# Projection stage of a fused attention and gated-FFN kernel: order of the row blocks, the x loads and the q stores

## The edit

The pairs run in a list `PAIRS`: blocks 0 and 1 in turns (four pairs of block 0, four of block 1, then each q tile for both), then block 2, the short block 4, block 3. Block 1's x gets a buffer of its own, and so does block 2's, while block 3 takes block 0's; the short block has its own x and staging tiles. On the load queue all eight x chunks of blocks 0 and 1 are asked for before the pairs, with table 0 after the first four and table 1 behind them; `wk` is asked for after the first variance is known, and fewer weights before the pairs. q is stored in two halves of four tiles. The casts of the down weights are spread out, the last into the main stage, where the waits for q and k become waits for the last q store alone. All transposed chunks from chunk 4 on are normalised and evicted on ScalarE in plain order.

```diff
-ORDER = [*range(12), 17, 12, 13, 14, 15, 18, 19, 16, 20, 21, 22, 23, 24]
-SLOT = dict(zip(range(4, NCK), [2, 4, 6, 8, 10, 12, 14, 15, 17, 19, 20, 22, 23, 25, 26, 28, 29, 31, 32, 34, 35]))
+PAIRS = [(0, p) for p in range(4)] + [(1, p) for p in range(4)]
+PAIRS += [(tb, p) for p in range(4, 9) for tb in (0, 1)]
+PAIRS += [(tb, p) for tb in (2, 4, 3) for p in range(9)]
+IDX = {pair: pp for pp, pair in enumerate(PAIRS)}
+ORDER = [*range(12), 16, 17, 18, 19, 12, 13, 14, 15, 20, 21, 22, 23, 24]
+SLOT = dict(zip(range(4, NCK), [0, 1, 2, 3, 6, 7, 9, 10, 12, 13, 15, 16, 19, 21, 23, 25, 26, 36, 38, 40, 42]))
...
+VALUES_AT = {16: 0, 18: 1, 26: 2, 35: 4, 44: 3}
+VALUE_ORDER = list(VALUES_AT.values())
+EVICT_V_AFTER = {14: 0, 15: 1, 19: 2, 20: 4}
+STORE_Q_AT = {10: (0, 0), 11: (1, 0), 18: (0, 1), 19: (1, 1), 24: (2, 0), 28: (2, 1), 33: (4, 0), 37: (4, 1), 42: (3, 0)}
+CAST_WD_AT = {7: 0, 12: 1, 17: 2, 22: 3, 27: 4, 31: 5, 35: 6}
...
-STATS_AT = {SLOT[i] - 4: i for i in range(5, NCK)}
-SHIFT_AT = {p + 1: i for p, i in STATS_AT.items()}
-XT_AT = {p: i for i, p in SLOT.items()}
-LOADX_AT = {max(SLOT[i] - 8, 0): i for i in range(7, NCK)}
+def by_step(f, items):
...
+XT_AT = by_step(lambda i: SLOT[i], range(4, NCK))
+STATS_AT = by_step(lambda i: max(SLOT[i] - 3, 1), range(6, NCK))
+SHIFT_AT = by_step(lambda i: max(SLOT[i] - 2, 2), range(6, NCK))
+LOADX_AT = by_step(lambda i: max(SLOT[i - 4] - 1, 0), range(8, NCK))
...
+        def cast_wd(e, ct):
+            e.dma_start(out=scr_wd[ct * 128:(ct + 1) * 128, :],
+                        in_=wd_i[ct * 128:(ct + 1) * 128, :]).then_inc(s_pd[ct], 16)
         def load_q(e, b):
-            e.wait_ge(s_qs[min(b // 4, NTB - 1)], 16 * 2)
+            for part in range(2):
+                e.wait_ge(s_qs[min(b // 4, NTB - 1)][part], 16 * 2)
...
             rst = [[sb1(f"rst{i}{h}", [128, 4, NPS, 128], BF16) for h in range(2)] for i in range(2)]
+            rst += [rst[0], rst[1], [sb1(f"rst4{h}", [128, 1, NPS, 128], BF16) for h in range(2)]]
...
             xa_tm = [sb1(f"xa_tm{i}", [128, E], BF16) for i in range(2)]
-            xna_fm = [sb1(f"xna_fm{i}", [128, 8, 512], BF16) for i in range(2)]
+            xna_fm = [sb1(f"xna_fm{i}", [128, 8, 512], BF16) for i in range(3)]
+            xna_fm += [xna_fm[0], sb1("xna_fm4", [128, 8, 128], BF16)]
...
                     e.dma_start(out=ident_sb[:], in_=iden).then_inc(s_iden, 16)
-                    e.dma_start(out=wk_sb[:].rearrange("p k n -> p (k n)"), in_=wk_f).then_inc(s_wk, 16)
...
                     e.wait_ge(s_const, 1)
-                    for i in range(5):
-                        rsqrt(i)
-                        if i in (1, 3, 4):
-                            load_wq(i // 2 if i < 4 else 2)
...
+                    rsqrt(0)
+                    e.dma_start(out=wk_sb[:].rearrange("p k n -> p (k n)"), in_=wk_f).then_inc(s_wk, 16)
+                    rsqrt(1)
+                    rsqrt(2)
+                    load_wq(0)
+                    rsqrt(3)
+                    load_wq(1)
+                    rsqrt(4)
+                    rsqrt(5)
                     for pp in range(NPP):
-                        tb, p = divmod(pp, 9)
+                        tb, p = PAIRS[pp]
                         t0, tn = TB[tb]
-                        if pp in STATS_AT:
-                            rsqrt(STATS_AT[pp])
-                        if pp < NPS - 3:
-                            load_wq(pp + 3)
+                        for i in STATS_AT.get(pp, []):
+                            rsqrt(i)
+                        if pp % 2 == 0 and pp // 2 + 2 < NPS:
+                            load_wq(pp // 2 + 2)
...
                             e.dma_start(out=wv_sb[:].rearrange("p k n -> p (k n)"), in_=wv_f).then_inc(s_wv, 16)
-                        if 10 <= pp < 34 and pp % 3 == 1:
-                            ct = (pp - 10) // 3
-                            e.dma_start(out=scr_wd[ct * 128:(ct + 1) * 128, :],
-                                        in_=wd_i[ct * 128:(ct + 1) * 128, :]).then_inc(s_pd[ct], 16)
-                        if pp in (27, 30, 33):
-                            m = (pp - 27) // 3
...
+                        if pp in CAST_WD_AT:
+                            cast_wd(e, CAST_WD_AT[pp])
+                        if pp in (39, 41, 43):
+                            m = (pp - 39) // 2
...
-                    def store_q(tb):
+                    def store_q(tb, part):
                         b0, n = TB[tb][0] // 128, TB[tb][1] // 128
-                        e.wait_ge(s_q1, 9 * tb + 9)
-                        e.wait_ge(s_q2, 9 * tb + 9)
+                        e.wait_ge(s_q1, IDX[tb, 4 * part + 4] + 1)
+                        e.wait_ge(s_q2, IDX[tb, 4 * part + 4] + 1)
                         for half in range(2):
-                            e.dma_start(out=scr_q[b0:b0 + n, half].rearrange("j r x -> r j x"),
-                                        in_=rst[tb % 2][half][:, 0:n].rearrange("r j a t -> r j (a t)")
-                                        ).then_inc(s_qs[tb], 16)
+                            e.dma_start(out=scr_q[b0:b0 + n, half].rearrange("j r (a t) -> r j a t", t=128)
+                                        [:, :, 4 * part:4 * part + 4],
+                                        in_=rst[tb][half][:, 0:n, 4 * part:4 * part + 4, :]).then_inc(s_qs[tb][part], 16)
                     def copy_k(part, t0, t1, last):
-                        e.wait_ge(s_q1, 9 * last + 1)
-                        e.wait_ge(s_q2, 9 * last + 1)
+                        e.wait_ge(s_q1, last + 1)
+                        e.wait_ge(s_q2, last + 1)
...
                         load_x(i)
-                        if i == 1:
-                            load_tab(0)
+                    load_tab(0)
+                    for i in range(4, 8):
+                        load_x(i)
+                    load_tab(1)
...
                     e.dma_start(out=lv_sb[:], in_=lvec).then_inc(s_lv, 16)
-                    for i in range(4, 7):
-                        load_x(i)
                     for pp in range(NPP):
-                        if pp in LOADX_AT:
-                            load_x(LOADX_AT[pp])
-                        if pp in (4, 11, 17, 18):
-                            load_tab({4: 1, 11: 2, 17: 3, 18: 4}[pp])
-                        if pp % 9 == 2 and pp >= 9:
-                            store_q(pp // 9 - 1)
-                        if pp == 16:
+                        for i in LOADX_AT.get(pp, []):
+                            load_x(i)
+                        if pp in (9, 11, 22):
+                            load_tab({9: 2, 11: 4, 22: 3}[pp])
+                        if pp in STORE_Q_AT:
+                            store_q(*STORE_Q_AT[pp])
+                        if pp == 21:
+                            copy_k(0, 0, 1536, IDX[2, 0])
+                        if pp == 23:
...
                                 load_q(e, b)
-                        if pp == 31:
-                            copy_k(0, 0, 2048, 3)
-                    copy_k(1, 2048, AW, 4)
-                    store_q(NTB - 1)
+                        if pp == 39:
+                            copy_k(1, 1536, AW, IDX[3, 0])
+                    for i in range(2):
+                        e.wait_ge(s_kc[i], 16 * 8)
+                        for tb in (2, 4):
+                            e.wait_ge(s_qs[tb][i], 16 * 2)
+                    store_q(3, 1)
...
-                    def pair(tb, p):
-                        pp = 9 * tb + p
+                    def pair(pp):
+                        tb, p = PAIRS[pp]
                         tn = TB[tb][1]
-                        if tb == 0:
-                            e.wait_ge(s_wks if p == 0 else s_wq[p - 1], 1 if p == 0 else 16)
+                        if p == 0:
+                            e.wait_ge(s_axv, NEED[tb])
+                        if pp == 0:
+                            e.wait_ge(s_wks, 1)
+                        elif tb == 0:
+                            e.wait_ge(s_wq[p - 1], 16)
...
                         transposes(i)
-                    for tb in range(NTB):
-                        e.wait_ge(s_axv, NEED[tb])
-                        for p in range(9):
-                            pair(tb, p)
-                            if 9 * tb + p in XT_AT:
-                                transposes(XT_AT[9 * tb + p])
-                        values(tb)
-                        if tb == 0:
+                    for pp in range(NPP):
+                        pair(pp)
+                        for i in XT_AT.get(pp, []):
+                            transposes(i)
+                        if pp in VALUES_AT:
+                            values(VALUES_AT[pp])
+                        if pp == 16:
...
                     stats(4)
+                    stats(5)
                     shift(4)
+                    shift(5)
                     for pp in range(NPP):
-                        tb, p = divmod(pp, 9)
```

(139 more changed lines are left out.)

## The computation

```python
xn = _layernorm(x)                       # x: [2, 16384, 1024] f32
s  = attn(xn)                            # differential window attention
g  = silu(ffn(xn))                       # int32 weights * 1/127, hidden 3072
return x + s * g
# attn: q1,q2 = x@Wq1, x@Wq2 (16 heads of 64); k1,k2,v = x@Wk1, x@Wk2, x@Wv (2 groups); rope on q, k
#   lam = clip(exp(lq1@lk1) - exp(lq2@lk2) + 0.8, 0.1, 0.9); windows of 256 keys, step 128
#   a = softmax(q1 k1^T / 8) v - lam * softmax(q2 k2^T / 8) v, cut to the first L rows; a @ Wout + bout
# ffn:  (silu(x @ w_gate^T) * (x @ w_up^T)) @ w_down^T
```

## The kernel as it stood

| | us |
|---|---|
| median of 3 runs (range) | 1624.58 (1495.98 to 1697.74) |
| profiled execution, its own time | 1508.73 |
| its span (slowest core, core 2) | 1507.2 |
| spans of the 8 cores | 1488.9 to 1507.2 |
| TensorE matmul busy | 1439.3 (95%) |
| VectorE / ScalarE / GpSimd busy | 973.4 / 811.8 / 749.9 |
| mean granted TensorE clock, core 1 / core 2 | 0.993 / 0.975 |
| DMA moved | 225.95 MB, mean 150 GB/s |

### Its profile

One profiled execution on the slowest core, in us unless ns is written; L12 is line 12 of the kernel. 1 busy time (PEld: TensorE's weight loads), 2 busy tenths in 40 slices (PEclk: granted clock), 3 DMA queues, 4 the chain that ended last, 5 costly groups with the idle time before them and its releaser, 6 DMA issues.

```text
span 1507.2 us, 27786 instructions; the slowest of 8 cores (1488.9 to 1507.2 us)
## 1 busy us (share of the span) xinstructions
PE 1439.3 (95%) x7505; PEld 627.8 (42%) x7650; DVE 973.4 (65%) x1805; ACT 811.8 (54%) x2494; POOL 749.9 (50%) x688
## 2 busy tenths in 40 slices
PE   3999989999989899999999999999999999999998
PEld 1444454444433334444444444444444444444443
DVE  4767757777766657777765457777654577777221
ACT  1223227777766665666654456666544466666100
POOL 2766744555546565445444544544444554554211
PEclk9878889999999999999999999999999999999999
DMA  7778855887648776545557954453588664442533
GB/s 183 162 191 176 203 175 121 161 188 174 162 107 197 188 162 161 117 90 117 121 146 210 250 145 102 106 117 89 136 231 204 178 137 106 103 105 61 178 112 127
DMA packets 202970, 225.95 MB, mean 150 GB/s; under 512 B 146497, under 2 KB 146754, under 8 KB 202562
## 3 DMA queue, kind: packets, MB, share of 16 engines
q1 hardware_dynamic: 196306, 198.18, 49.8%
q0 software_dynamic: 6512, 25.99, 11.1%
HBM read 177.15 MB, written 44.56 MB: 147 GB/s over the span
## 4 chain that ended last, share of the span: by engine, by line
PE 69%; DVE 5%; issue 4%; ACT 3%; POOL 2%; DMA 1%; SPq 1%; DVEq 0%; POOLq 0%; ACTq 0%
PE ps_f L886 19%; PE ps_f L857 18%; PE ps_f L866 18%; PE ps_m L933 6%; PE ps_s L827 4%; DVE negm L964 3%; POOL p_sb L699 2%; PE ps_m L919 2%; ACT p_sb L1054 2%; DMA dT_sb<-d_sb 1%; ACT tnh L1091 1%; DVE u_sb L997 1%; PE ps_m L903 1%; SPq L763 0%; ACT xn_tm L1083 0%
## 5 line engine op out<-in xcount | busy, mean ns | idle before, releaser
L1054 ACT ACTIVATE p_sb<-ps_s,negm 128x256 bf16<-128x256 f32 x1024 | 475.3, 473 | 291.2 <-DVE negm L964 289.2
L699 POOL TENSOR_TENSOR p_sb<-p_sb,rl 128x1024 bf16<-128x1024 bf16 x256 | 479.0, 1892 | 19.3 <-POOL rl L693 1.3
L857 PE MATMUL ps_f<-xn_fm,wgut 128*128 128x512 bf16 x1471 | 355.9, 381 | 7.8 <-issue 4.5
L866 PE MATMUL ps_f<-xn_fm,wgut 128*128 128x512 bf16 x1517 | 362.4, 380 | 1.0
L964 DVE TENSOR_REDUCE negm<-ps_s 128x2 f32<-128x512 f32 x512 | 327.9, 682 | 37.5 <-PE ps_s L827 37.1
L886 PE MATMUL ps_f<-h_sb,wd_sb 128*128 128x512 bf16 x1504 | 343.4, 380 | 2.6 <-issue 1.1
L1091 ACT ACTIVATE tnh<-ps_f,zbias 128x512 f32<-128x512 f32 x256 | 175.3, 685 | 173.2 <-PE ps_f L886 172.0
L693 POOL TENSOR_TENSOR rl<-rz,lamc 128x8 f32<-128x8 f32 x128 | 26.5, 207 | 486.2 <-DVE rz L971 486.2
L997 DVE SCALAR_TENSOR_TENSOR u_sb<-tnh,ps_f 128x512 bf16<-128x512 f32 x192 | 132.0, 687 | 162.8 <-ACT tnh L1091 162.8
L866 PEld LDWEIGHTS ps_f<-xn_fm,wgut 128*128 128x128 bf16 x1536 | 150.6, 98 | 182.1 <-issue 1.6
L886 PEld LDWEIGHTS ps_f<-h_sb,wd_sb 128*128 128x128 bf16 x1536 | 145.2, 98 | 181.1 <-issue 16.1
(11 more groups left out here) (77 smaller groups left out, 890.4 us busy)
## 6 DMA issues: line engine op xcount, KB each, us to landing
wgut<-scr_gu SPq DMA_DIRECT2D x72, 512.0 KB, 3.7
wd_sb<-scr_wd SPq DMA_DIRECT2D x43, 768.0 KB, 5.8
xw<-x_res SPq DMA_DIRECT2D x64, 256.0 KB, 4.3
out<-xw SPq DMA_DIRECT2D x64, 256.0 KB, 3.2
wgut<-wgu_i POOLq DMA_DIRECT2D x24, 512.0 KB, 8.0
scr_gu<-wgut SPq DMA_DIRECT2D x24, 512.0 KB, 5.5
xc<-x_ffn SPq DMA_DIRECT2D x24, 512.0 KB, 3.8
xa_f<-x_attn SPq DMA_DIRECT2D x17, 512.0 KB, 8.3
```

What stands on the lines that cost most here:

```text
L699: e.tensor_tensor(p4, p4, rl[:, (u // 2) % 4, i:i + 4].unsqueeze(2).to_broadcast([128, 4, 256]), ALU.mult).then_inc(s_sc, 1)
L857: ins = e.matmul(ps_f[gate_use(i) % 3][:], wgut[w % NWB][:, k, :], half_of(xn_fm[:, k, :], hf), start=(k == 0), stop=(k == 7))
L866: ins = e.matmul(ps_f[(gate_use(i) + 1) % 3][:], wgut[w % NWB][:, 8 + k, :], half_of(xn_fm[:, k, :], hf), start=(k == 0), stop=(k == 7))
L1054: ins = e.activation(p_sb[u % 4][:, h, p, :], ps_s[(2 * u + h) % 3][:, p, :], AF.Exp, bias=negm[:, u % 4, i:i + 1], scale=1.0, accum_out=z ...
```

## Measured

New time over old: 0.9944, so faster.

The kernel after took 1492.14 us (median of 6 runs) against 1498.49 us of the kernel before (6 runs beside it); the ratio is 0.9944, 95% interval 0.9918 to 0.9971, some 8 us faster. In some executions the cores of one die have a lower clock, and those take longer (up to 1697.74 us before, 1734.61 us after); the ratio is of the others. The profiled execution took 1490.83 us, with cores from 1480.9 to 1489.3 us.

What follows compares the result with a forecast made beforehand. TensorE bounds the projections (first 205 us or so) except in a few gaps; 3 and about 8 us make 11 on core 1, 6 to 10 by the slowest core, from 1,496 to 1,509 to 1,491 us, 8 in 10 between 1,476 and 1,511.

Steps and rivals of the forecast that it cites:

- less than 1%: Whole kernel: 6 to 10 us gained, as the slowest core counts; within 2% was given 0.84.
- 8 of its 11 us: Projections, core like core 1: 3 us from the start, about 8 from two blocks in turns, 11 in all.
- the casts pushed towards the end: Slower side: later casts delay the main stage's first tiles; with block 1's late x, 20 us lost.
- the long rotation wait: Core 1, projections: TensorE's 5.8 us wait for rotation temporaries on VectorE; turns should remove most of it.
- about 8 together: Projections, core 1: blocks in turns remove the 3.6 us x wait and most of the 5.8 us rotation wait.
- the 3.6 us wait for block 1's x: Core 1: TensorE's wait for an x tile of the next block; turns bring it in earlier, so it should go.
- The start: First x tiles: moving the wk load, x rows and tables leaves less sharing of the DMA; 3 us off 21.8.
- The 21.8 us wait for the first x tiles: Core 1, up to 215 us: TensorE's waits for the first normalised x tiles; 3 us were to come off.
- the three stretches: Core 1: slices not full of TensorE work, 60 to 70, 130 to 160 and 195 to 205 us, said to hold the waits.
- The short block and the end: Short block keeps its latency-bound pairs; at the end a full pair must drain before the main stage; nothing counted.
- Core 2 as the measure: Slowest core, TensorE busy 136.05 of 140 us: at most 4 us of gaps, 2 or 3 at start; 6 to 10 overall.
- The way to the slower side: Block 1's x tiles late behind wk, tables and wq, main stage's first tiles delayed: 20 us lost; over 2% slower 0.08.

## Afterwards

### Why the prediction was right in time and wrong in the cause

The time, 1,491 us forecast and 1492.14 measured, and "less than 1%" held: the ratio is 0.9944 (0.9918 to 0.9971). The terms behind it did not, so that the total came out is luck: the sum gave 8 of its 11 us to a part that brought nothing, and nothing to the part that brought most.

**The main cause is a part that the sum left out: the spacing of the down-weight casts**, the transfers that GpSimd issues to turn int weights into bf16 in DRAM. The prediction named them only on the slower side, as "the casts pushed towards the end". Spreading the casts alone, in the kernel before, gave 0.9931 (0.9909 to 0.9954); issuing them as before, in the kernel after, gave 1.0004 (0.9980 to 1.0028). The mechanism: the casts and the load queue's x rows are in flight at the same time. With a cast every 11 to 13 us a load of 512 KB took 12.4 us (median, 23.0 at most, core 1), with one every 19 to 22 us 6.7 (11.3 at most). With the casts alone spread, x loads issued from 100 to 152 us with a cast in flight took 10.8 us and the others 4.4 (medians, eight cores); in the kernel before all 59 were issued with one in flight, at 12.6 us. In the kernel after, which stores q in halves, the two differ less, 9.0 and 7.5. A late chunk holds VectorE, whose statistics stand in order ahead of a rotation (7.47 us), and through the rotation TensorE (5.77 us, core 1 of the kernel before). The Trainium skill, "DMA: Bandwidth & Descriptors", section "Issuing engines are not separate DMA queues", says that transfers started by different engines run on the same 16 DMA engines and interleave; the medians above agree.

**The step that failed: the long rotation wait was put down to the blocks' order.** The prediction took the 5.8 us wait of TensorE for the rotation as something that two blocks in turns (pairs of block 0 and of block 1 in alternation) would end, "about 8 together" with the 3.6 us wait for block 1's x. TensorE's row named VectorE as releaser; what VectorE itself waited for was a late x load. With the turns undone in the kernel after, it kept all its gain, 0.9914 (0.9889 to 0.9940), and the main stage began 3.9 us sooner in its profile. The 3.6 us wait ahead of block 1 fell to 1.6 us in the kernel after, but without the turns it went altogether, on all cores: so the turns aren't needed for that either. The earlier places of the transposes of block 1's chunks, which both kernels have, are the likely reason; no run parts them. They have a price in both: TensorE now stands ahead of its second pair until block 1's first chunk is normalised, 3.95 us on core 1 with the turns and 2.64 without.

**The start was mis-sized downwards.** Three microseconds were forecast for x rows first and `wk` after the first variance; done alone it was worth 0.9969 (0.9952 to 0.9987), about 4.6 us, with the first pair 7 us sooner. In the kernel after only 1.7 us of lead are left by the end of block 2. (The 21.8 us wait for the first x tiles lies in the first 25 us, in none of the three stretches where the prediction placed the waits; its sum doesn't use that.)

**The short block and the end:** counting nothing was right. With the short block last the kernel measured 0.9929 (0.9907 to 0.9951), no different from the change. The block cost 12.6 us before and 12.8 after, the handover to the main stage 3.8 and 4.6.

**Core 2 as the measure:** the smaller figure, 6 to 10 us, was drawn from a core with a mean granted clock of 0.80, on which the terms named (4 of gaps, 2 or 3 at the start) give 7 at most. The measured gain of some 8 us lies inside, but not for that reason: the kernel after has 0.96 or more on all cores there, and the six cores without the lower clock in the kernel before gained 10.7 us in the mean of their spans.

**The way to the slower side** (late x for block 1 and late weights for the main stage, 1,520 us) came true in part: the 3.95 us wait, and VectorE's wait of 5.25 us for an x load at 101 us (core 1), after which TensorE stood 2.1 us ahead of block 2. The cast moved into the main stage cost nothing that shows.

The kernel before, with the start and the casts alone, reached 0.9911 (0.9877 to 0.9944). Neither the turns, nor the two-part stores (alone 1.0028, 1.0000 to 1.0056), nor the place of the short block is needed for the outcome. Left open: what the turns cost in time, as the intervals overlap, and which of the casts matters. The one moved to the main stage was issued at 173 us in the kernel before, after the long wait had ended (149.5 us), so it isn't behind that wait; whether it brings some of the rest was not tried. Nor was the spacing parted from the first casts' earlier start.

### What to carry to other kernels

When a compute engine's long wait ends with another engine, ask what that engine waited for, back to the transfer, before giving the wait to a part of the change. Background transfers that nothing waits for (weight casts, stores) belong in the sum: space them by what the stage's own loads need, since here a load that took twice as long stopped VectorE, and TensorE behind it. A deeper queue of loads didn't help here, where the transfers themselves were behind: with six buffers for four the wait came later, by three pairs on core 1, and the ratio was 0.9989 (0.9968 to 1.0011).

### What the runs showed of the hardware

After a wait of 5.77 us, on core 1 of the kernel before, TensorE's next 16 matmuls took 3.57 and 3.11 us a group of eight, where 1.89 is the rule; the granted clock in the six microseconds from 150 us was 0.56, a mix of its two levels (1.2 and 2.4 GHz):

```profile
150.00:156.00 6.00, 6.00 (x17) 2.06 (x15) 3.64 (x7) 3.05 (x3) 4.66 (x6) 0.56 0.74 192
```

So a wait in the middle of the stage cost about half as much again as it lasted (3.57 + 3.11 - 2 x 1.89 = 2.9 us). And a core with a lower clock can hide the wait of the others: in the kernel before TensorE of cores 2 and 3, at a mean of 0.80 from 60 to 200 us, had no wait ahead of block 3 at all.
